# Beginning of the narrow attentions: keys and masks issued first, second queries between the first scores, and Pool's gathers ahead of its masks

**Trace summary.** The page is one execution under the profiler, slowest core; times in us unless marked ns, Lnnn a source line. Parts: engine busy times, 40 slices in busy tenths (PEclk is TensorE's granted clock), DMA queues, the critical chain, the costliest instruction groups (busy, mean ns, idle before and its releaser), DMA issues.

```text
span 1762.3 us, 29997 instructions
## 1 busy us (share of the span) xinstructions
PE 1375.6 (78%) x9690; PEld 1017.9 (58%) x9690; DVE 837.2 (48%) x2160; ACT 701.7 (40%) x1711; POOL 363.7 (21%) x389
## 2 busy tenths in 40 slices
PE   1559749999779999999999769659999469995880
PEld 0449726666456666666666559525666236664770
DVE  5452146664445555555455442235554335545542
ACT  0114305555246766666666314214444224452110
POOL 1335343330100000000000035322220100001646
PEclk9869969999889999999999769869999779996895
DMA  3325533430200000000010035432321033320462
GB/s 117 90 64 165 136 103 96 114 105 28 87 1 4 4 0 3 3 0 3 3 53 11 24 97 158 105 87 81 90 80 41 22 89 90 85 69 25 137 140 70
DMA packets 107528, 118.14 MB, mean 67 GB/s; under 512 B 17444, under 2 KB 85048, under 8 KB 106792
## 3 DMA queue, kind: packets, MB, share of 16 engines
q1 hardware_dynamic: 81176, 92.51, 17.6%
q0 software_dynamic: 7488, 15.35, 4.0%
q10 hardware_dynamic: 18768, 9.05, 1.7%
HBM read 84.08 MB, written 33.46 MB: 67 GB/s over the span
## 4 chain that ended last, share of the span: by engine, by line
PE 47%; DVE 15%; issue 14%; ACT 14%; DMA 4%; POOL 3%; SPq 2%; DVEq 1%; ACTq 0%; POOLq 0%
ACT shared L2357 7%; PE scores L701 6%; PE probs_ps L713 5%; ACT attn_work L2380 4%; PE probs_ps L1517 3%; PE probs_ps L1520 3%; PE mixed L1533 3%; PE scores L1497 3%; PE scores L1499 3%; DVE shared L2303 2%; PE scores L2190 2%; PE misc L2230 2%; DVE attn_neg_max L1730 2%; DVE wide_neg_max L2292 2%; PE misc L2176 1%
## 5 line engine op out<-in xcount | busy, mean ns | idle before, releaser
L1730 DVE TENSOR_REDUCE attn_neg_max<-scores 128x4 f32<-128x1024 f32 (+1 forms) x192 | 214.8, 1131 | 200.2 <-PE scores L1499 136.4
L1855 ACT ACTIVATE shared<-probs_ps 128x512 f32<-128x512 f32 (+1 forms) x384 | 196.0, 562 | 148.2 <-PE probs_ps L1520 145.6
L2357 ACT ACTIVATE shared<-scores,wide_neg_max 128x384 f32<-128x384 f32 x256 | 151.8, 593 | 162.1 <-DVE wide_neg_max L2292 115.8
L1520 PE MATMUL probs_ps<-attn_q,attn_k_own 128*128 128x256 f32 (+1 forms) x768 | 194.6, 364 | 0.0
L231 POOL TENSOR_SCALAR ln_var<-ln_mv 128x2 f32<-128x2 f32 (+2 forms) x41 | 9.4, 230 | 792.3 <-DVE ln_mv L223 770.2
L1100 POOL DMA_INDIRECT w_up<-moe_table_x,table_lists x138 | 132.6, 961 | 146.2 <-issue 70.6
L2292 DVE TENSOR_REDUCE wide_neg_max<-scores 128x1 f32<-128x384 f32 x256 | 130.6, 551 | 51.0 <-PE scores L2193 50.2
L1520 PEld LDWEIGHTS probs_ps<-attn_q,attn_k_own 128*128 128x128 f32 x768 | 145.4, 197 | 12.1
L701 PE MATMUL scores<-xnt_stage,w_up 128*128 128x256 f32 x552 | 136.1, 391 | 3.3 <-DVE xnt_stage L916 2.1
L1499 PE MATMUL scores<-attn_k_own,attn_q 128*128 128x512 f32 x256 | 136.6, 601 | 0.0
L1497 PE MATMUL scores<-attn_mask,ident_bf 128*128 128x512 bf16 x256 | 103.2, 403 | 38.6 <-DMA attn_k_own<-attn_rows_k 36.4
(11 more groups left out here) (274 smaller groups left out, 2337.6 us busy)
## 6 DMA issues: line engine op xcount, KB each, us to landing
w_up<-in_l_up SPq DMA_DIRECT2D x69, 256.0 KB, 2.5
attn_q<-attn_rows_q SPq DMA_DIRECT2D x48, 256.0 KB
attn_rows_k<-attn_work SPq DMA_DIRECT2D x96, 96.0 KB, 1.9
attn_rows_q<-attn_work SPq DMA_DIRECT2D x96, 96.0 KB, 1.9
attn_k_own<-attn_rows_k SPq DMA_DIRECT2D x192, 48.0 KB
moe_table_y<-w_up ACTq DMA_DIRECT2D x69, 128.0 KB
w_down<-in_l_down SPq DMA_DIRECT2D x2, 2048.0 KB, 7.9
attn_work<-in_l_mask SPq DMA_DIRECT2D x8, 512.0 KB, 4.2
```

Of the source, the lines that this page charges most:

```text
L1520: ins = nc.tensor.matmul(heads[:, i, seen], self.m.k_own[:, s, g, 2 * pair + i, kt * P:(kt + 1) * P], self.m.q[:, s, g, seen], start=False ...
L1730: nc.vector.tensor_reduce(self.m.neg_max[:, qt, :, g], scores, AX.X, ALU.max, negate=True).then_inc(self.scores_drained.sem, 1)
L1855: nc.scalar.activation(out, scores, ACT.Exp, scale=float(1 / np.sqrt(HD))).then_inc(self.probs_drained.sem, 1)
L2357: nc.scalar.activation(self.probs[:, p % 2, n, :], k.scores[:, n, 0:S + MEM], ACT.Exp, bias=self.neg_max[:, p % 2, n:n + 1], accum_out=sel ...
```

**Timings so far.**

| | before |
|---|---|
| median of 3 runs | 1769.58 us (1767.07 to 1776.2) |
| the profiled execution: time, span | 1764.15 us, 1762.3 us |
| mean granted TensorE clock | 0.906 of full speed |
| TensorE matmul / VectorE / ScalarE / Pool busy | 78% / 48% / 40% / 21% of the span |
| share of the chain that ended last | TensorE 47%, VectorE 15%, issue 14%, ScalarE 14%, DMA 4%, Pool 3%, SyncE queue 2% |
| first scores of batch 0, first scores of batch 1, first pass 2 | |
| - integer mask | 237.49, 259.74, 262.30 us |
| - boolean mask | 1154.92, 1179.02, 1183.83 us |
| - causal | 1417.04, 1436.81, 1438.69 us |

**Computes.**

```python
# integer mask (block 1); keys and values come from the context, queries from the normalised x
x = x + jnp.tanh(g_xattn[1]) * _L1_xattn_ref(_layernorm(x), ctx_1024, ctx_1024, mask_BxSxS2_ik1, ...)
    Q, K, V = (heads of query @ w_q.T, key @ w_k.T, value @ w_v.T)
    scores = einsum('bhqd,bhkd->bhqk', Q, K) / sqrt(8); scores = where(mask == 0, -1e9, scores)
    out = einsum('bhqk,bhkd->bhqd', softmax(scores), V) @ w_o.T
# boolean mask (block 3): the same with biases, where(mask, -1e15, scores)
# causal (inside the feed-forward layer of block 3): queries, keys and values all from layernorm(x)
```

**Patch.** In the masked attentions (integer and boolean), the keys of batches 0 and 1 are projected, split, stored and fetched first; the queries follow. In all three, the queries of batch 1 are projected after groups 0 and 1 of the first scores, in the causal attention together with the keys of batch 1, and the normalised x of batch 1 is transposed before the first scores. The semaphore that counts fetches is now one for each batch slot and half, and keys and queries are stored, waited for and fetched apart. The transfer of the first maxima stands last in the beginning. On Pool, the masks of batches 0 and 1 come before the first gathers, and in each later turn the gathers come before the masks. `first_maxima` and `first_uses` renumber the uses of the scores slots accordingly.

```diff
     def tensor(self, pe):
+        def project(w, b):
+            n = self.first_uses(w, b)
+            if w:
+                self.t_keys(pe, b, b, n % 2, n, b)
+            else:
+                self.t_queries(pe, b, n % 2, n, b)
         if self.kind == "causal":
             self.t_xnt(pe, 0, 0)
-            self.t_keys(pe, 0, 0, 0, 0, 0)
+            project(1, 0)
         else:
-            self.t_keys(pe, 0, 0, 0, 0, 0)
+            project(1, 0)
+            project(1, 1)
             self.t_xnt(pe, 0, 0)
...
-        self.t_queries(pe, 0, 1, 1, 0)
+        project(0, 0)
+        self.t_xnt(pe, 1, 1)
         for g in range(NG):
-            if g == 1:
-                self.t_xnt(pe, 1, 1)
             if g == 2:
-                self.t_keys(pe, 1, 1, 0, 6, 1)
+                if self.kind == "causal":
+                    project(1, 1)
+                project(0, 1)
             for qt in range(TPB):
                 self.t_pass1(pe, 0, 0, self.first_maxima(g, qt), g, qt)
-        self.t_queries(pe, 1, 1, 11, 1)
         self.t_values(pe, 0, 2)
-        self.t_max(pe, 3, 11)
+        self.t_max(pe, 3, 12)
...
     def vector(self, dve, order):
+        if self.kind != "causal":
+            split(1, 0)
+            split(1, 1)
         self.v_fetch(dve, order, 0, 0)
         self.v_stats(dve, order, 0)
+        self.v_scale(dve, 0)
+        self.v_fetch(dve, order, 1, 1)
         if self.kind == "causal":
-            self.v_scale(dve, 0)
-            self.v_split(dve, 1, 0, 1)
-        else:
-            self.v_split(dve, 1, 0, 1)
-            self.v_scale(dve, 0)
+            split(1, 0)
+        split(0, 0)
+        self.v_stats(dve, order, 1)
         dve.wait_ge(*self.misc_full(1))
-        self.v_fetch(dve, order, 1, 1)
-        self.v_stats(dve, order, 1)
-        self.v_split(dve, 0, 1, 2)
         self.v_scale(dve, 1)
         for g in range(NG):
             if g == 2:
-                self.v_split(dve, 1, 0, 3)
+                if self.kind == "causal":
+                    split(1, 1)
+                split(0, 1)
             for qt in range(TPB):
                 self.v_max(dve, self.first_maxima(g, qt), g, qt)
         self.v_max_t(dve, 0, 3)
-        self.v_split(dve, 0, 1, 4)
...
     def g_fed(self, pool, order):
         for b in range(2):
+            self.g_masks(pool, b, b, self.scores_full(0), self.probs_full(0))
+        for b in range(2):
             self.fed.gpsimd_gather(pool, b)
         for b in range(B):
             self.k.ln_pool(pool, order, TPB, self.stats, self.rstd, b + 1)
-            self.g_masks(pool, b, b % 2, self.scores_full(Step(b - 2).scores if b > 1 else 0),
-                         self.probs_full(16 * (b - 1) if b > 1 else 0))
-            if b + 2 < B:
-                self.fed.gpsimd_gather(pool, b + 2)
+            for n in {0: (), 1: (2, 3)}.get(b, (b + 2,)):
+                if n < B:
+                    self.fed.gpsimd_gather(pool, n)
+            if b > 1:
+                self.g_masks(pool, b, b % 2, self.scores_full(Step(b - 2).scores), self.probs_full(16 * (b - 1)))
...
     def sync(self, sp):
+        masked = self.kind != "causal"
+        if masked:
+            for b in range(2):
+                self.d_store(sp, b, 1, self.first_uses(1, b))
+            for b in range(2):
+                self.d_stored(sp, b, 1)
+                for h in range(2):
+                    self.d_spread(sp, b, h, 1)
         for b in range(2):
-            self.d_store(sp, b, 1, 6 * b)
-            self.d_store(sp, b, 0, 11 if b else 1)
-            if b == 1:
-                self.d_max(sp, 0, 3)
-            self.d_stored(sp, b)
-            for h in range(2):
-                self.d_spread(sp, b, h)
+            for w in ([] if masked else [1]) + [0]:
+                self.d_store(sp, b, w, self.first_uses(w, b))
+            for w in ([] if masked else [1]) + [0]:
+                self.d_stored(sp, b, w)
+                for h in range(2):
+                    self.d_spread(sp, b, h, w)
+        self.d_max(sp, 0, 3)
```

More of the change, by code:

```diff
@@ L1429, in __init__ @@
         self.stored = [c(f"attn_rows_stored{n}", 64 * B) for n in "qk"]
-        self.spread = [c(f"attn_rows_spread{h}", 80 * B) for h in range(2)]
+        self.spread = [[c(f"attn_rows_spread{b}{h}", 40 * B) for h in range(2)] for b in range(2)]
         self.max_spread = c("attn_max_spread", 16 * B)
@@ L1459, in first_maxima, with first_uses @@
     def first_maxima(self, g, qt):
-        n = 2 + 2 * g + qt + (1 if g >= 2 else 0)
+        if self.kind == "causal":
+            n = 2 + 2 * g + qt + (2 if g >= 2 else 0)
+        else:
+            n = 3 + 2 * g + qt + (1 if g >= 2 else 0)
         return n, n % 2
+    def first_uses(self, w, b):
+        if self.kind == "causal":
+            return {(1, 0): 0, (0, 0): 1, (1, 1): 6, (0, 1): 7}[w, b]
+        return {(1, 0): 0, (1, 1): 1, (0, 0): 2, (0, 1): 7}[w, b]
     def t_fill_scores(self, pe, n):
@@ L1475, in t_pass1 @@
         if g % 2 == 0 and qt == 0:
-            pe.wait_ge(*self.spread[g // 2](80 * (b + 1)))
+            pe.wait_ge(*self.spread[s][g // 2](40 * (b - s) + 80))
         if g == 0 and qt == 0:
@@ L1811, in vector, with split @@
         order.wait()
+        def split(w, b):
+            nth = 2 * b + 2 - w if self.kind == "causal" else 1 + b + 2 * (1 - w)
+            self.v_split(dve, w, self.first_uses(w, b) % 2, nth)
+        if self.kind != "causal":
+            split(1, 0)
+            split(1, 1)
         self.v_fetch(dve, order, 0, 0)
         self.v_stats(dve, order, 0)
+        self.v_scale(dve, 0)
+        self.v_fetch(dve, order, 1, 1)
         if self.kind == "causal":
-            self.v_scale(dve, 0)
-            self.v_split(dve, 1, 0, 1)
-        else:
-            self.v_split(dve, 1, 0, 1)
-            self.v_scale(dve, 0)
+            split(1, 0)
+        split(0, 0)
+        self.v_stats(dve, order, 1)
         dve.wait_ge(*self.misc_full(1))
-        self.v_fetch(dve, order, 1, 1)
-        self.v_stats(dve, order, 1)
-        self.v_split(dve, 0, 1, 2)
         self.v_scale(dve, 1)
@@ L1926, in scalar, with split @@
             act.wait_ge(*self.biases_loaded(32 * (1 + GH)))
-        if self.kind == "causal":
[L1928 to L1933, removed]
+        def split(w, b):
+            n = self.first_uses(w, b)
+            self.s_split(act, w, n % 2, n, b)
+        if self.kind != "causal":
+            split(1, 0)
+            split(1, 1)
+        self.s_xnt(act, 0, 0)
+        if self.kind == "causal":
+            split(1, 0)
+        split(0, 0)
         self.s_xnt(act, 1, 1)
-        self.s_split(act, 1, 0, 6, 1)
-        self.s_split(act, 0, 1, 11, 1)
+        if self.kind == "causal":
+            split(1, 1)
+        split(0, 1)
         self.s_values(act, 0, 2)
@@ L2008, in d_store, with d_spread @@
                 .then_inc(self.stored[which].sem, 16)
-    def d_spread(self, sp, s, h):
+    def d_spread(self, sp, s, h, which):
         g = slice(2 * h, 2 * h + 2)
-        sp.dma_start(self.m.q[:, s, g, :].bitcast(F32),
-                     self.m.rows_q[s].rearrange("i j (d g) n -> (i j d) g n", g=NG)[:, g, :]).then_inc(self.spread[h].sem, 16)
+        if which == 0:
+            sp.dma_start(self.m.q[:, s, g, :].bitcast(F32),
+                         self.m.rows_q[s].rearrange("i j (d g) n -> (i j d) g n", g=NG)[:, g, :])\
+                .then_inc(self.spread[s][h].sem, 16)
+            return
         for i in range(GH):
@@ L2017, in d_spread, with d_stored @@
                          self.m.rows_k[s, i].rearrange("j (d g) n -> (j d) g n", g=NG)[:, g, :])\
[L2018 to L2023, removed]
+                .then_inc(self.spread[s][h].sem, 16)
+    def d_stored(self, sp, b, which):
+        sp.wait_ge(*self.stored[which](64 * (b + 1)))
+        apart(sp, self.k)
     def d_max(self, sp, s, n):
@@ L2039, in d_step @@
             self.d_batch(sp, b + 2, s)
-            sp.wait_ge(*self.spread[1](80 * (b + 1)))
-            apart(sp, self.k)
+            for h in range(2):
+                sp.wait_ge(*self.spread[s][h](40 * (b - s) + 80))
+                apart(sp, self.k)
             self.d_store(sp, s, 1, st.keys)
             self.d_store(sp, s, 0, st.queries)
-            self.d_stored(sp, b + 2)
+            for w in (1, 0):
+                self.d_stored(sp, b + 2, w)
             sp.wait_ge(*self.probs_full(16 * b + 8))
             apart(sp, self.k)
-            self.d_spread(sp, s, 0)
+            for w in (0, 1):
+                self.d_spread(sp, s, 0, w)
         if st.leads:
@@ L2052, in d_step @@
             apart(sp, self.k)
-            self.d_spread(sp, s, 1)
+            for w in (0, 1):
+                self.d_spread(sp, s, 1, w)
     def sync(self, sp):
@@ L2075, in sync @@
             self.d_batch(sp, b, b)
-        for b in range(2):
-            self.d_store(sp, b, 1, 6 * b)
-            self.d_store(sp, b, 0, 11 if b else 1)
-            if b == 1:
```

(14 more changed lines are left out.)

**Forecast.** The prediction took TensorE's waits for a serial chain through memory as the limit where the change acts. About 11 (integer), 12.5 (boolean) and 3 us (causal), summed as 26 us, gave 1743 us, range 1734 to 1754.

**Outcome.** The kernel now needs 1.6% less time.

The changed kernel takes 1742.39 us (median of 4 runs, 1739.11 to 1745.15), the kernel before 1770.53 us in the runs beside it. The ratio is 0.9837 with a 95% interval of 0.9805 to 0.9869, so it is faster by 1.3 to 2.0%. The profiled execution of the changed kernel has a span of 1737.3 us against 1762.3 us, 25.0 us less.

The account below looks back on a forecast made before the run.

Parts of the forecast that it names:

- The keys' trip through memory leaves the path: Masked attentions, first scores: only queries stay on the chain, so the first wait shrinks by about 2.3 us each.
- the waits of 8.0 and 8.1 us before the second scores go: Masked attentions: second queries, projected after half of the first scores, return before the rest end; 8.0 and 8.1 us gained.
- The round trip of the row maxima is exposed: Masked attentions' beginnings: the maxima's own round trip, no longer hidden, gives back 1 to 2 us each.
- TensorE stays at the higher clock and the second projection leaves the tail: Masked attentions: a further gain of 2 to 3 us each.
- The totals of 11 us (integer) and 12.5 us (boolean): Masked attentions: forecast gain of each, about 11 us and 12.5 us, after what is given back.
- The causal attention gains 3 us: Causal attention: keys can't move ahead; first scores start as before, second ones about 3 us earlier.
- Pool's masks ahead of the gathers are free: Pool, beginning: two batches' masks, 7.9 us, move ahead of the gathers into a gap of 12.31 us at no cost.
- Neutral in the turns: Pool, steady turns: gathers were already a turn ahead, so putting them before the masks neither gains nor costs.
- The way to a slower time: Turns: query mask behind four gathers delays next scores 5 us in 12 turns, 60 us, 1803 us; slower by over 0.5%: 0.02.
- The sum of 26 us: Whole kernel: gains of about 11 and 12.5 us in the masked attentions and about 3 us in the causal one.

**Why the prediction was right.**

The main cause of the gain is that TensorE's wait before the scores of the second batch went in both masked attentions: 8.0 us became 1.4 in the integer one and 8.5 became 0.6 in the boolean one. When these scores start, 20.6 of the 25.4 us that the two attentions gained are there, 5.0 of them already at the scores of the first batch. With the second batch's queries alone put back behind the first scores (and the transfer of the maxima with them) the waits were 6.9 us again and the kernel took 1756.95 us; with the keys alone put back into their old order they were 3.8 and 3.3 us, the first scores' waits rose from 2.9 to 5.6 us, and it took 1755.43 us. The changed kernel took 1742.39 us and the kernel before 1770.53 us, so either part undone loses about half of the 28.1 us: both are needed.

Point by point, for the forecast of 1743 us:

- The keys' trip through memory leaves the path, so the first scores start about 2.3 us earlier in each masked attention: 2.8 and 2.2 us. Of the 2.8, 2.0 come from the fetch (4.96 us from its issue to the scores before, 3.00 after) and the rest from an earlier store that lands sooner.
- The second batch's queries, projected amid the first scores, return in time, so the waits of 8.0 and 8.1 us before the second scores go: right but for the 1.4 and 0.6 us that are left, because the queries' store and fetch end just after the first scores.
- The round trip of the row maxima is exposed and gives 1 to 2 us back in each: this didn't come in the masked attentions. No wait for the transfer of the maxima shows in their beginnings; the second batch's scores and values fill that time.
- TensorE stays at the higher clock and the second projection leaves the tail, 2 to 3 us each: not a constant. From second scores to the first pass 2 the boolean attention gained 2.0 us, with the clock at 1.00 instead of 0.50 of full speed, and the integer one 0.3 us, at 0.59 instead of 0.50. The boolean attention's stretch (us; busy us and count of PE, PEld, DVE, ACT, POOL; granted clock; DMA share; GB/s), before and then after:

```profile
1179.02:1183.62 4.60, 4.60 (x13) 2.70 (x13) 1.23 (x1) 0.00 (x0) 0.00 (x0) 0.50 0.33 104
```

```profile
1157.34:1159.92 2.58, 2.58 (x12) 1.61 (x13) 1.23 (x1) 0.00 (x0) 0.00 (x0) 1.00 0.12 38
```

- The totals of 11 us (integer) and 12.5 us (boolean): 10.4 and 15.0. The middle of the forecast's own terms is 11.3 and 11.4, and its 12.5 lies just above their upper end. In another execution of the very same masked code (only the causal fetches differed) it came out the other way, 13.0 and 10.4 us, 23.4 in all. So neither the split nor the 25.4 us is fixed to better than about 2 us.
- The causal attention gains 3 us: mis-sized, it gave about 1. Its second wait did shrink, from transposes of the maxima to second scores 8.18 us before and 2.58 us after, but 3.0 us went into the stretch between its first scores and these transposes (11.59 us before, 14.56 after). There both projections of batch 1 now stand in the middle of the first scores, and the granted clock was 0.59 against 0.76; why it stayed low is open. And its first scores came 0.8 us later from the projection, not at the same time, since the query fetch stands behind 3.25 us of key fetches; with the old fetch order put back it was 0.7 us less.
- Pool's masks ahead of the gathers are free: right, the first gather started within 0.05 us of before. Neutral in the turns: nearly, 26.20 us a turn against 26.30. But the order was not worth nothing in the beginning: put back alone the kernel took 1747.45 us, 5.1 us more (intervals just overlapping), with the first scores 1.2 and 0.6 us later, held by Pool's masks and gathers until the second normalisation was ready. The prediction had no term for that.
- The way to a slower time, in which each turn's query mask, now behind four gathers, holds up the next turn by 5 us: it didn't come. The first such mask of the boolean attention ends at 1173.28 us, and the scores that need it start at 1181.97 us, after a wait of 0.70 us for a key fetch; in the whole profile nothing waits for a mask.

The sum of 26 us (its parts add to 26.5) held: 25.0 in the profiled pair, 28.1 between the medians. The mechanism was right, but that the sum came so close is partly luck: the causal term was 2 us too large, the masked attentions came out 1.9 us above their 23.5, and within these a cost that didn't come stood against a gain from the clock that came only in part.

**What to carry to other kernels.**

A round trip through memory costs time only where nothing else can run: move what doesn't depend on the late input ahead of it (keys and masks), and cut the first stage so that the next batch's trip starts in its middle rather than at its end. Both had to be done here: with either left undone, a wait of 3 to 7 us stayed before the second scores. Count such a gain by the moment at which the next stage starts, not by the wait that vanished: a 10.1 us wait that became 2.9 us was worth 2.8 us.

**What the runs showed of the hardware.**

The granted clock after a short wait differed between executions of the same code, and that moved a beginning by several microseconds. In the boolean attention, from the second scores on, the windows of the changed kernel (the last three figures are granted clock, DMA share and GB/s):

```profile
1157.30:1167.50 10.20, 9.39 (x59) 5.76 (x60) 6.29 (x14) 3.64 (x7) 1.64 (x3) 1.00 0.09 29
```

And those of the kernel that differs from it only in the later causal attention's fetches:

```profile
1157.90:1171.00 13.10, 12.38 (x58) 7.35 (x58) 6.06 (x14) 3.75 (x7) 1.40 (x3) 0.74 0.07 25
```

About as many matmuls take 9.39 us at a clock of 1.00 (2.4 GHz) and 12.38 us at 0.74 (part of it at 1.2 GHz), after waits of 0.62 and 0.78 us. Counted from the first gather the second kernel is 1.3 us behind at the second scores and 4.6 us at the end of the attention. The Trainium skill, "TensorE: Matmul & The Clock Gate", Part 1, gives two levels, 1.2 and 2.4 GHz, and says that the point at which the clock rises varies from run to run; the traces agree: a scores matmul of 512 columns takes 0.99 or 0.58 us, and the boolean attention's first scores get faster about 2.6 us after their start in the one execution and 6 us in the other. A difference of 2 to 5 us between two profiles of such kernels should be looked up in the granted clock before it is put down to the code.

The stores to memory took 1.9 us from issue to landing (median, 96 KB each), before and after. The Trainium skill, "DMA: Bandwidth & Descriptors", section "Anatomy of one DMA — SWDGE (gpsimd) path", gives a fixed cost of about 2.0 us, and the time of the bytes on top, for one transfer issued from Pool; these, issued from SyncE, landed a little sooner than that. The change left this landing time as it was; it took the queueing in front of the fetch away, 0.41 us of issue for each key fetch and 1.64 for four, and moved the trips to where other work hides them.
